# Operands of the first attention round requested after the sixth instead of the fourth chunk of stage one

### What is the reference?

```python
def reference(x, W_qkv, W_o, Wg, bg, W1, b1, W2, b2, c, wmod):
    sa, ca, ga, sb, cb, gb = split6(silu(c) @ wmod)      # per batch
    ga, gb = away_from_zero(ga), away_from_zero(gb)      # at least 0.25 in size
    h = layernorm(x) * (1 + ca) + sa
    q, k, v = heads(h @ W_qkv.T)
    scores = q @ k.T * hd ** -0.5 - slopes * (pos_k - pos_q)
    x = x + ga * (softmax(causal(scores)) @ v) @ W_o.T
    h = layernorm(x) * (1 + cb) + sb
    e = argmax(h @ Wg + bg)
    return x + gb * (gelu(h @ W1[e] + b1[e]) @ W2[e] + b2[e])
```

### What does the change do?

The block that waits for batch 0's stores and for the tables, and then requests the operands of round 0, stands behind the stores and weight loads of chunk n = 5 (the sixth) instead of n = 3 (the fourth). Its waits keep their counts, which are those of the chunks 0 to 3. Nothing else is changed.

```diff
                     for m in RAW_LOADS.get(n, ()):
                         load_raw(m)
-                    if n == CPB - 1:
+                    if n == CPB + 1:
 
                         for i in range(NPARTS):
                             sp.wait_ge(parts_out[i], 32 * len(range(i, CPB * NF, NPARTS)))
                         sp.wait_ge(tables_out, 16 * TABLES)
                         load_round(sp, g, 0, 0)
```

### What does the profiler show before the change?

How to read it: one execution, slowest core, us unless ns; L and a number is a source line. 1 busy time by engine, 2 the same in 40 slices (tenths; PEclk the granted TensorE clock), 3 DMA queues, 4 the chain that set the end, 5 groups by cost and what they waited for, 6 DMA issues and landing times. The chain is left out here.

```text
span 1271.2 us, 26492 instructions
## 1 busy us (share of the span) xinstructions
PE 1128.6 (89%) x9355; PEld 556.3 (44%) x9355; DVE 945.0 (74%) x1571; ACT 874.2 (69%) x1774; POOL 525.4 (41%) x859
## 2 busy tenths in 40 slices
PE   7887588899999999999999999999699089999995
PEld 4544222232332333333333333322287069999874
DVE  5645689898899998999999998990088446666653
ACT  3665245588788888888888888887465056666663
POOL 3000024365566656656746631101038514444432
PEclk9997678899899999999999999998799589999998
DMA  9895701133123142241241130000299712222210
GB/s 307 278 310 157 167 5 39 38 75 58 68 66 100 43 86 79 67 83 55 72 94 43 54 59 10 2 10 9 71 290 332 200 39 71 73 74 66 62 43 6
DMA packets 96194, 119.60 MB, mean 94 GB/s; under 512 B 30197, under 2 KB 79609, under 8 KB 94846
## 3 DMA queue, kind: packets, MB, share of 16 engines
q1 hardware_dynamic: 90786, 105.29, 30.4%
q0 software_dynamic: 5280, 12.61, 3.1%
HBM read 82.36 MB, written 37.07 MB: 94 GB/s over the span
## 5 line engine op out<-in xcount | busy, mean ns | idle before, releaser
L1166 DVE TENSOR_REDUCE part<-ps_s 128x2 f32<-128x1024 f32 (+2 forms) x576 | 636.5, 1158 | 63.6 <-PE ps_s L1031 42.4
L1128 ACT ACTIVATE pr<-ps_w 128x512 f32<-128x512 f32 (+2 forms) x1152 | 579.3, 578 | 139.1 <-PE ps_w L1056 132.2
L1056 PE MATMUL ps_w<-qh,kh 53*128 53x512 f16 (+3 forms) x1280 | 333.7, 358 | 21.8 <-DMA qh<-mrow 12.7
L1076 PE MATMUL ps_o<-pr,vall 128*32 128x512 f32 (+3 forms) x2560 | 308.2, 556 | 0.3
L1031 PE MATMUL ps_s<-kh,qh 51*128 51x512 f16 (+3 forms) x1280 | 269.1, 363 | 28.1 <-DVE part L1166 22.2
L1056 PEld LDWEIGHTS ps_w<-qh,kh 53*128 53x128 f16 x1280 | 96.7, 95 | 278.5 <-ACT pr L1128 225.0
L1211 POOL TENSOR_SCALAR_AFFINE_SELECT pr<-pr 128x512 f32<-128x512 f32 x128 | 80.2, 637 | 201.3 <-ACT pr L1128 200.4
L1249 POOL TENSOR_SCALAR wst<-wst,ffn 128x256 f32<-128x256 f32 x128 | 118.4, 925 | 100.6 <-ACT pr L1128 99.1
L1877 ACT ACTIVATE ge<-ps,b1c,ffn 128x256 f32<-128x256 f32 (+1 forms) x184 | 86.7, 520 | 81.0 <-PE ps L1822 81.0
L1900 DVE SCALAR_TENSOR_TENSOR gp<-ge,ffn,gp 128x512 f16<-128x512 f32 (+1 forms) x92 | 62.0, 673 | 92.7 <-ACT gp L1880 92.7
L1822 PE MATMUL ps<-hp,w1p 128*128 128x256 f16 (+1 forms) x1104 | 118.1, 262 | 5.8 <-DVE hp L1892 5.6
(11 more groups left out here) (224 smaller groups left out, 1114.6 us busy)
## 6 DMA issues: line engine op xcount, KB each, us to landing
w1p<-in_w_dram SPq DMA_DIRECT2D x8, 1024.0 KB, 8.6
w1p<-in_w SPq DMA_DIRECT2D x8, 1024.0 KB, 10.0
qk_rows<-parts SPq DMA_DIRECT2D x64, 128.0 KB, 3.2
wst<-in_w_dram SPq DMA_DIRECT2D x16, 512.0 KB, 4.2
wst<-in_w SPq DMA_DIRECT2D x16, 512.0 KB, 3.5
w_rows<-parts SPq DMA_DIRECT2D x16, 512.0 KB, 3.3
w2p<-w_rows SPq DMA_DIRECT2D x8, 1024.0 KB, 9.2
qh<-qk_rows SPq DMA_DIRECT2D x48, 128.0 KB
```

Of the source, the lines that this page charges most:

```text
L1056: mm = nc.tensor.matmul(ps_w[:, bank, n * w:(n + 1) * w], kh[r % 2][row:row + R_ALL, j % 2, kb * P:(kb + 1) * P], qh[r % 2][row:row + R_AL ...
L1076: mm = nc.tensor.matmul(ps_o[HW * j:HW * (j + 1), col:CH], vall[:, b * (S // P) + kb, at:at + HW], pr[:, (r * NS + s) % NPR, j, col:CH], s ...
L1128: nc.scalar.activation(pr[:, gs % NPR, j:j + h, col:CH], ps_w[:, n % NW, 0:h * w].rearrange("p (h q) -> p h q", h=h), ACT.Exp, scale=exp_s ...
L1166: nc.vector.tensor_reduce(into, ps_s[:, at % 2, :, 0:h * n].rearrange("p b (h k) -> p b h k", h=h), AX.X, ALU.max).then_inc(s_read, 1)
```

### How long did it take before?

| | us |
|---|---|
| median of three runs | 1274.6 (1272.77 to 1275.13) |
| profiled execution, its own time | 1272.95 |
| its span in the profile | 1271.2 |

### Did it help?

Run time went down by 0.85%.

| | before | after |
|---|---|---|
| median of six runs each in one comparison, us | 1273.16 (1266.95 to 1275.13) | 1259.96 (1257.93 to 1263.29) |
| span of the profiled execution, us | 1271.2 | 1257.0 |
| mean granted clock of it | 0.938 | 0.951 |
| attention's first matmul, us | 135.29 | 124.89 |

The ratio is 0.9915, with a 95% interval of 0.9892 to 0.9938: faster by 0.85%. On the 1274.6 us of before that is 10.8 us (7.9 to 13.8), or 1263.8 us. The raw medians differ by 13.2 us, inside that interval; single executions of the kernel before lay anywhere between 1263.33 and 1276.24 us in the comparisons of this document, so the ratio is the number to go by.

A forecast was written before the change was run, and what follows sets the result against it. TensorE and ScalarE were taken as paced by stage one's chunks, the sixth stalled by stores queued behind 14 operand transfers. 1274.6 - 10.5 (sixth chunk) + 0.4 (eighth chunk's wait) = 1264.5 us, range 1261.5 to 1270.0.

The forecast's parts named there:

- the saving in the sixth chunk: Stage one, sixth chunk: 24.83 us shrinks to 13.13, 11.7 us less some 1.2, so 10.5 us saved.
- The 1.2 us taken off: Sixth chunk: a wait about like the fourth chunk's 1.28 us stays, behind the weight loads alone.
- when the stores land: Seventh chunk's stores queue behind the transfers, through near 111 us, and land near 113 us.
- what that costs: Eighth chunk needs its first buffer near 114 us: wait 0 to 2 us, 0.4 us in the sum.
- the order in one queue makes the wait: Stage one: fifth chunk's stores wait behind 14 transfers sharing their queue, which take some 10 to 11 us of it.
- The prediction's strongest rival: Whole wait reappears in the eighth chunk, 1275 to 1277 us; no chance of its own, within 0.2% had 0.07.

### Why was the prediction right?

The change made the kernel faster by 0.85% (interval 0.62 to 1.08%), 10.8 us; forecast were 10.1 us, to 1264.5 us with a range of 1261.5 to 1270.0. Applied to the 1274.6 us from which the forecast started, the ratio gives 1263.8 us, inside the range; the raw median after, 1259.96 us, came in a comparison where the kernel before too ran lower (1273.16 us), and lies 1.5 us under that range.

**Main cause.** The 14 transfers that bring the operands of the first attention round, 1.6 MB, keep all DMA engines of the core busy for some 12 us (an estimate: 1.6 MB at 128 to 135 GB/s): with the change, at 103 to 111 us, the DMA share was 1.05 at 128 GB/s, where weight loads reach near 380 GB/s. Requested behind the fourth chunk, at 78.12 us, they delayed the fifth chunk's stores, so that ScalarE could not write its parts buffers again for 11.64 us, and the sixth chunk took 24.83 us instead of 13.13. Requested behind the sixth chunk they hold back the seventh chunk's stores and with them the eighth chunk, where it costs 1.7 us, and 0.6 us of attention's start. Attention started 10.40 us earlier. With the request taken out of stage one altogether the stall in the sixth chunk was gone too, which shows that it belonged to these transfers.

**Right: the saving in the sixth chunk.** Forecast were 11.7 us less 1.2 for a wait that stays. The whole 11.70 us came: its first buffer no longer waited for any store. The 1.2 us taken off were an error: 13.13 us is the period of a chunk whose first write waits 1.04 us for TensorE anyway, and one whose first write waits 1.28 us for a store (the fourth before, the fifth after) takes 13.38 us, only 0.25 more. Of the 11.70 us, 10.7 are the time by which the stores held the write back (99.17 us, its input ready near 88.4). The other 1.0 fits the fall of the clock that went with it, though no run separates the two. In the kernel before, TensorE had idled 10.81 us when the seventh chunk was turned (transposed), and the granted clock was 0.50 (1.2 GHz) at 100 to 109 us; the 16 matmuls for v took 5.29 us there and 3.62 us after. Before:

```profile
104.49 1.97 PE L838 MATMUL ps_t<-const,xn 128*128 128x128 f32 x8 [10.81 <-DVE xn L594]
106.25 5.29 PE L890 MATMUL ps_v<-wqkv,hT 128*128 128x256 f32 x16
```

After, at a granted clock of 1.00:

```profile
95.42 3.62 PE L890 MATMUL ps_v<-wqkv,hT 128*128 128x256 f32 x16
```

**Mis-sized: when the stores land; right: what that costs.** The seventh chunk's first stores were forecast to land near 113 us, the eighth chunk to need its buffer near 114, the wait to be 0 to 2 us. The request went out at 100.07 us as forecast, but the write that waits for the stores came only at 115.62 us, 15.55 us behind it where 13 were forecast (the transfers took some 12 us by the estimate above, not 10 to 11), and ScalarE stood idle for 5.42 us. Its input was ready only at 113.9 us, so the delay was 1.7 us, inside the forecast; forecast for the total were 0.4, and 0.6 reached attention's start: the eighth chunk's last two writes came 0.59 us later in their chunk (7.42 us behind its first projection, 6.83 before). The first round's operands were in time, as forecast: attention's first matmul waited for no transfer. An idle time named in a profile is not what it costs: these 5.42 us cost 0.6, the 11.64 us before cost 11.70.

**Luck in the sum.** Forecast were 11.7 - 1.2 - 0.4 = 10.1 us. In the profiles attention starts 11.70 - 0.59 - 0.11 - 0.60 = 10.40 us earlier. The 1.2 us that should not have been taken off happened to be near the 0.59 + 0.11 us by which the stretch ahead of the sixth chunk and the seventh chunk were longer in that execution, which were not forecast. And the eighth chunk needed its buffer near 114 us, as said, only because the seventh took 11.74 us and not the 13.1 of the forecast, while the sixth began 0.59 us late; two periods of 13.1 us and 2 us more behind 86.55 us would be 114.8.

**Wrong: that the order in one queue makes the wait.** The prediction said that the fifth chunk's stores wait since they stand behind the transfers in one queue. With the transfers on GpSimd's queue, and the first store requested before them, the wait was 11.68 us and the time unchanged (ratio 1.0009, 0.9979 to 1.0039). So the order was not needed for the wait. What the two runs have in common is that the DMA engines were taken: at 88 to 94 us their share was 1.07 with the two queues. The sum did not suffer, because its saving was read from the two chunks' periods, which are the same under either account. The Trainium skill states in "DMA: Bandwidth & Descriptors", section "Issuing engines are not separate DMA queues", that transfers started by different engines run on the same 16 DMA engines and interleave. This run agrees: 11.68 us on two queues, 11.64 on one.

**Why the rate is low.** Each of the 14 transfers writes 16 partitions or fewer, the weight loads 128. The Trainium skill, "SBUF — State Buffer", section "Door 1: The DMA port swizzle", says that DMA bandwidth depends on how many of the 16 SBUF ports a transfer's partitions reach, and gives a measured 104 GB/s for partitions 0 to 15 at 1 MiB. Here it was 128 GB/s with the change and 135 GB/s in a kernel with the weights ahead of them cut to 1/16, for a chain of such transfers; the measurements decide. The transfers are also smaller than the weight loads, 128 KB against 1 MB. No run changed the number of partitions or the size, so why the rate is low is not shown here.

**Why the later place costs so little.** Before, the fifth chunk's first store held the write back by 10.7 us (used at 99.17 us, its input ready near 88.4); after, the seventh's by 1.7. Three things make the 9.0 us between them, in the traces' own times. The request comes 4.9 us earlier in its chunk period: 4.70 us after the next chunk's first projection before, 0.20 us ahead of it after. From the request to the write that waits for the store it is 21.05 us before and 15.55 after, 5.5 us less, with no weights and no x left to load; with the three weight loads ahead cut to 1/16 it was 18.11 us, so 2.9 us of the 5.5 are weights, and what the rest is was not tried. And the seventh chunk is 1.4 us shorter than the fifth before (11.74 against 13.13), which takes that much slack back: 4.9 + 5.5 - 1.4 = 9.0 us.

**Against the rivals.** The prediction's strongest rival was that the whole wait comes back in the eighth chunk; 1.7 us of it did. Lateness itself can cost: with the request at the start of attention the first scores waited to 140.32 us, and the kernel took 1271.94 us (ratio to before 1.0021, 0.9995 to 1.0047). One chunk earlier than the change is worse too: attention at 129.90 us. There a wait of 5.09 us fell into the seventh chunk, behind which norm and transposition of the eighth still stood, and that chunk took 17.28 us, 5.5 more than with the change: the wait went into the end whole. Twice the parts buffers, with the request left behind the fourth chunk, brought attention forward by 1.58 us only, since VectorE then waited 9.15 us for the seventh chunk's x, held back by the same transfers. With the change no x is left to load when they start.

**Still open.** The profiled executions differ by 3.8 us more than attention's start explains. The part behind that point took 1135.9 us before and 1132.1 after, and 1133.3 (weights cut), 1131.8 (eight buffers), 1135.5 (behind the fifth chunk) and 1135.6 us (other queue) in kernels where stage one gained 3.4, 1.6, 5.4 and -0.2 us. It follows no gain, so I take it for the swing of single executions; that the change has no part in it is not shown. The time of the kernel before went with the granted clock: among its 19 executions in one comparison, those with a mean of 0.938 to 0.940 took 1269.11 to 1275.50 us, those with 0.946 to 0.949 1263.33 to 1268.29 us, and the profiled one before had 0.938.

### What carries over to other kernels?

A prefetch is not free just because its result is needed late: here it occupied the DMA engines, and what pays is whatever has to land next, a store that frees a buffer or a load that is needed soon. Look for the stretch where the DMA share is full but GB/s is low, and put that transfer where no load is due and no buffer is wanted soon, and still its whole length ahead of its first use; another queue (ratio 1.0009 here) or more buffers for one of the victims (0.9981) changed nothing clear of noise. Price a wait by when its other input was ready, not by the idle time in the profile, and look whether the granted clock fell in it.

### What did the runs show of the hardware that was not expected?

- The fifth chunk's stores, requested on SyncE's queue ahead of GpSimd's 14 transfers, landed no sooner than when they stood behind those in one queue: 99.56 against 99.17 us for the write that waits for them.
- Fourteen transfers of at most 128 KB each, into 16 partitions or fewer, held the DMA share at 1.05 with 128 GB/s moved (135 GB/s with the weight loads ahead cut to 1/16), a third of the 347 to 411 GB/s of the weight loads at 75 to 85 us of the same trace.
